# Output tiles of the first attention in pairs of both batches, in two pairs of PSUM banks

## Chip, cores and metric

One core of one Trainium2 chip runs the whole program. The metric is the device time of one execution in microseconds; the profile is one further execution of the same program, taken by the hardware profiler. TensorE, VectorE, ScalarE, GpSimd and the DMA queues run side by side and wait for each other by semaphores that the program sets by hand.

## What is computed

The program is a small network of four blocks, each added to its input after a layer norm: a gated linear attention, a quantized FFN, a second linear attention, and a mixture of experts. The change lies in the first block. Cut to what matters there:

```
B, L, D, M = 2, 1024, 256, 64
shift = silu(causal_depthwise_conv(x));  residual = shift
r, k  = split(shift @ in_proj_w.T)                       # M each
ch    = sigmoid(x @ ch_gate_w0.T @ ch_gate_w1.T + ch_gate_b1)
u     = ch * x
sel, tau = softplus(mg[..., :M]), sigmoid(mg[..., M:])   # mg = shift @ mem_gate_w.T + mem_gate_b
it_gate  = sel ** tau;  g = -sel * tau
k     = k / norm(k) * it_gate
S_t   = exp(g_t)[:, None] * S_{t-1} + k_t[:, None] * u_t[None, :]
o_t   = M ** -0.5 * (r_t @ S_t)
x     = x + o + residual * residual_weight
```

## The kernel before

The 2 x 1024 tokens are 16 tiles of 128 rows. The first attention runs in two halves `h` of 512 tokens of both batches, so a half has four chunks `j` of each batch; `J = h * CH + j` is the chunk (0 to 7) and `k = B * J + b` the tile (0 to 15). The 64 state rows of batch 0 lie on partitions 0 to 63, those of batch 1 on 64 to 127.

TensorE's order is written out by hand. For each half it makes the products of keys and queries inside a chunk (a base group `n = 0` and seven levels, each level on operands that VectorE scales in `level(h, n)`), into banks 0 to 5; VectorE gathers them into `AT`, which ends with `a_ready`. The keys are transposed, ScalarE copies them (`keys_turned`, L703), products of keys and gated inputs make the state increments in banks 6 and 7, and VectorE folds them into `S` (L1478). Then come the output tiles (L1052 to L1072): `AT` times the gated rows, 256 columns over 128 rows; for `J > 0` the queries `Rt` times the state `S`, 256 columns over the 64 rows of one batch; and two 128-wide products of `shift` with the diagonal `rwdiag` (L1066). All four add up in one bank, 4 or 5 in turn, and VectorE adds the tile to `X` (L1492), which counts `x1_ready`. A tile waits for the add of the tile two before it:

```
if k >= 2:
    pe.wait_ge(x1_ready, k - 1)
o = PS[4 + k % 2][:, 0:D]
```

Most products go through the helper `mm` (L884), so the profile puts them on one line and they are told apart by shape; a product in fp32 shows as two instructions. `keep_clock(bank, times)` issues products of `w1H` with itself whose results nobody reads; in h=1 there are 22 of them between the products of level 0 and those of level 1, four behind each later level, and 28 among the state increments.

Between the tiles of h=0 other work is queued on the same engines. TensorE makes the gate products `input_gate(4)` to `input_gate(7)` behind tiles 1 to 4, ten fp16 products each, into banks 3, 0, 1 and 2 (`GATE_BANK`). ScalarE reads them with a sigmoid (`gates(range(4, 8))`, L654, counts `ch_ready`), in its fixed order after `log_q(1)` (L641) and `key_scale(1)` (L699). GpSimd multiplies the gates into the input rows (L471, counts `u_ready`) and then converts the weights of the next blocks (L478 for `gateQ`, `upQ`, `downQ`; L483 and L484 for `qkvH`, `qkvL`, `outH`, `outL`), each as its DMA lands. VectorE's loop over `k` holds `softplus(1)` before add 2 (L1364 to L1374), `key_exponent(1)` before add 4 (L1385 to L1388), `scale_keys(1)` before add 5 (L1393, L1395), `level(1, 0)` and `level(1, 1)` before adds 6 and 7 (L1423 to L1426), and statistics for the next norm (L1408). From `n = 2` on, `level(h, n)` waits until the products of group `n - 1` are done, as it overwrites their operands:

```
if n >= 2:
    dve.wait_ge(lvl_ps, (len(LEVELS) + 1) * h + n)
```

In h=1 the transposes of the next block's rows (`turn`, L912) follow tile 13, and VectorE takes their low parts (L1401) behind add 14. The FFN (`gate_up`) starts in banks 2 to 5 after add 14 and, from its second part on, add 15.

Of the kernel before, what the change touches and what calls it, by code (L numbers as in the profile page):

```python
# [11 lines left out]
ALU = mybir.AluOpType  # L12
# [3 lines left out]
P = 128  # L16
B, L, D = 2, 1024, 256
NT = B * L // P
TB = NT // B
C = D // P  # L20
M = 64
TAPS = 4
HALF = L // 2
CH = HALF // P
# [118 lines left out]
def build(nc, x, consts, small, b1row, inT, memT, w0T, w1T, gateT, upT, downT, sdown, wqkv, wout, wg, w1, w2, out):  # L143
# [8 lines left out]
    with ctx:  # L152
# [3 lines left out]
        X = sb("X", [P, NT, D])  # L156
# [17 lines left out]
        rwdiag = sb("rwdiag", [P, C, P])  # L174
# [11 lines left out]
        XNB, XNC, XNR = (sb(f"XN{q}", [P, GT, D]) for q in "BCR")  # L186
# [28 lines left out]
        XN = cut([NT, D])  # L215
        xnT = cut([C, B, TAPS - 1 + L])
        shift = cut([C, B, L])
# [3 lines left out]
        Rt, Kt, Zt, TAU, Ut, PP, Wt, RX, T1, SEL = (cut([L]) for _ in range(10))  # L221
# [3 lines left out]
        AT = cut([2 * CH, P])  # L225
# [66 lines left out]
        PS = [psum[:, i, :] for i in range(8)]  # L292

        HID_BANK = (4, 5, 0, 1)
        GATE_BANK = (4, 5, 4, 5, 3, 0, 1, 2)
        PLACES_BANK, LOGITS_BANK = (3, 3, 3, 3), (5, 5, 5, 5)
        DEN_BANK = [(4, 2), (4, 2), (6, 7), (4, 2)]
        AO_BANK = [(6, 7, 6, 7)] * NG
# [583 lines left out]
        def _(pe):  # L882
            def mm(o, l, r, start=True, stop=True):
                return nc.tensor.matmul(o, l, r, start=start, stop=stop)  # L884
# [20 lines left out]
            def turn(n, rows, ready, ps_ready, read):  # L905

                take(0)
                take(1)
                for t in range(GT):
                    pe.wait_ge(ready, n * GT + t + 1)  # L910
                    for c in range(C):
                        ins = nc.tensor.transpose(PS[c][:, t * P:(t + 1) * P], rows[:, t, c * P:(c + 1) * P], ident)  # L912
                ins.then_inc(ps_ready, 1)
                free[0], free[1] = (read, C * n + 1), (read, C * n + 2)
# [74 lines left out]
            for h in range(2):  # L989
                cs = slice(h * HALF, (h + 1) * HALF)  # L990

                for n, span in enumerate([0] + LEVELS):
                    if n == 0:
                        pe.wait_ge(kfin, h + 1)
                        if h:
                            pe.wait_ge(a_ready, h)
                            pe.wait_ge(ch_ready, NT // 2)
                        kk, qq = Kt[:, cs], Rt[:, cs]
                    else:
                        pe.wait_ge(lvl_ready, len(LEVELS) * h + n)  # L1000
                        kk, qq = KTL[n % 2], QT[n % 2]
                    if h == 0 and n == 4:
                        pe.wait_ge(ssm_ready, 2)
                        pe.wait_ge(ch_ready, 4)
                    for b in range(B):
                        rows = slice(b * M, (b + 1) * M)
                        for j in range(CH):
                            at = j * P
                            if n <= 4:
                                for w in range(P // WIN):  # L1010
                                    w0 = at + w * WIN
                                    o = PS[3 * b + n // 4][:, (n % 4) * P + j * WIN:(n % 4) * P + (j + 1) * WIN]
                                    ins = mm(o[w * WIN:(w + 1) * WIN, :],
                                             kk[rows, w0:w0 + WIN], qq[rows, w0:w0 + WIN])
                            else:
                                for w in range(P // (2 * span)):
                                    w0 = at + w * 2 * span
                                    o = PS[3 * b + WIDE[span][0]][:, WIDE[span][1] + j * span:WIDE[span][1] + (j + 1) * span]
                                    ins = mm(o[2 * span * w:2 * span * w + span, :], kk[rows, w0:w0 + span],
                                             qq[rows, w0 + span:w0 + 2 * span])  # L1020
                    ins.then_inc(lvl_ps, 1)
                    if h == 0 and n == 4:
                        pe.wait_ge(e_u_ready, 2)
                    if h == 0 and n >= 4 or h and n >= 2:
                        keep_clock(6, 4)
                    if h and n == 1:
                        keep_clock(6, 22)

                pe.wait_ge(qk_ready, h + 1)
                if h:  # L1030
                    pe.wait_ge(kt_ready, h)
                else:
                    pe.wait_ge(e_u_ready, 2)
                for j in range(CH):
                    ins = nc.tensor.transpose(PS[7][:, j * P:(j + 1) * P], Kt[:, h * HALF + j * P:h * HALF + (j + 1) * P], ident)
                ins.then_inc(kt_ps, 1)
                pe.wait_ge(kt_ready, h + 1)
                pe.wait_ge(u_ready, NT // 4 * (h + 1))
                for j in range(CH):
                    J = h * CH + j  # L1040
                    if J < TB - 1:
                        if j == 2:
                            pe.wait_ge(wide_placed, h + 1)
                            keep_clock(5, 12 + 16 * h)
                        if J >= 2:
                            pe.wait_ge(s_ready, J - 1)
                        for b in range(B):
                            ins = mm(PS[6 + J % 2][b * M:(b + 1) * M, 0:D], KTs[:, j, b * M:(b + 1) * M],
                                     XN[:, b * TB + J, :])
                        ins.then_inc(ds_ps, 1)  # L1050
                pe.wait_ge(a_ready, h + 1)
                for j in range(CH):  # L1052
                    J = h * CH + j
                    if J:
                        pe.wait_ge(s_ready, J)
                    for b in range(B):
                        k = B * J + b
                        if k >= 2:
                            pe.wait_ge(x1_ready, k - 1)
                        o = PS[4 + k % 2][:, 0:D]  # L1060
                        js = slice(J * P, (J + 1) * P)
                        mm(o, AT[:, b * CH + j, :], XN[:, b * TB + J, :], True, False)
                        if J:
                            mm(o, Rt[b * M:(b + 1) * M, js], S[b * M:(b + 1) * M, J, :], False, False)
                        for c in range(C):
                            ins = nc.tensor.matmul(o[:, c * P:(c + 1) * P], shift[:, c, b, js], rwdiag[:, c, :], start=False,  # L1066
                                                   stop=c == C - 1)
                        ins.then_inc(o_ps, 1)
                        if k == NT - 3:
                            turn(0, XNB, b_xn, b_xn_ps, b_xl)  # L1070
                        if k in (1, 2, 3, 4):
                            input_gate(k + 3)  # L1072


            def gate_up(n, m):
# [205 lines left out]
        def _(dve):  # L1281
# [150 lines left out]
            for h in range(2):  # L1432
# [47 lines left out]
                for k in range(B * CH):  # L1480
                    j, b = divmod(k, B)
                    t = b * TB + h * CH + j
                    if h == 0 and k == 2:
                        softplus(1)
                    if h == 0 and k == 4:
                        key_exponent(1)
                    if h == 0 and k == 5:
                        scale_keys(1)
                    if h == 0 and k in (6, 7):
                        level(1, k - 6)  # L1490
                    dve.wait_ge(o_ps, B * h * CH + k + 1)
                    v(V.tensor_tensor(X[:, t, :], X[:, t, :], PS[4 + k % 2][:, 0:D], ALU.add), x1_ready)  # L1492
                    if h and k == B * CH - 2:
                        low(0, xhB, xlB, b_xh, b_xl)

                    for i in {B * CH // 2: range(2), B * CH // 2 + 1: range(2, 4), B * CH - 2: range(4, B * CH - 2),
                              B * CH - 1: range(B * CH - 2, B * CH - 1)}.get(k, ()) if h == 0 else {0: (), B * CH - 1: (k,)}.get(k, (k - 1,)):
                        bn_tile(h, i)
                    if h and k == B * CH - 2:
                        bn_tile(1, k).settle()  # L1500
                        aggregate(range(GT, 2 * GT), b_stats)
                    if h and k == 0:
                        bn_tile(0, B * CH - 1)
                        v.settle()
                        for n in (0, 2):
                            aggregate(range(n * GT, (n + 1) * GT), b_stats)
                    if h and k == CH - 1:
                        rows(0, XNB, (b_rstd, 1), b_xn, b_xn_ps)
# [295 lines left out]
```

## Time and profile before

| what | value |
|---|---|
| median of 3 runs | 594.44 us (591.39 to 597.96) |
| the profiled execution | 594.19 us |
| its span, first to last instruction | 592.2 us |
| mean granted clock of TensorE | 0.902 |
| TensorE busy | 490.8 us, 83% of the span |
| VectorE busy | 361.4 us, 61% |

The span leaves out 2.0 us of the profiled execution. Busy time is a share of the whole span, over stages of different kinds; a matmul's end is modelled, so neighbouring matmuls overlap in the table and their pitch is read from their starts.

### The profile page before, as it was taken

Reading aid. Unit: us, or ns where it says so; the run is one execution under the profiler, and the core shown is the slowest. Engines: PE = TensorE matmul, PEld = TensorE weight load, DVE = VectorE, ACT = ScalarE, POOL = GpSimd, SP = SyncE. Lnnn points to the kernel's source line nnn. Section 1 sums busy time; section 2 is a strip of 40 time slices with the busy share of each in tenths; the row PEclk is TensorE's granted clock in tenths of the full one; section 3 lists DMA queues with packets and bytes.
Section 4 is the critical chain, followed back from the end, with each engine's and each line's share of the span. In section 5 each row is a group of like instructions: output and inputs, shape, how many; then the busy total and the mean of one; then the engine's idle time right before and its main releaser. Section 6 shows DMA issues by size and latency. Waiting matters only on the chain.

```text
span 592.2 us, 10524 instructions
## 1 busy us (share of the span) xinstructions
PE 490.8 (83%) x4057; PEld 334.4 (56%) x4057; DVE 361.4 (61%) x826; ACT 250.4 (42%) x471; POOL 244.9 (41%) x164
## 2 busy tenths in 40 slices
PE   1869789899899799796954508999999999999992
PEld 1423455556345355443523506888787878788882
DVE  5996668986568979878898732534434252615220
ACT  1896613012646464562413303534435262525330
POOL 4101103340414242332373771284665738393822
PEclk9997779769989899897885658999999999999997
DMA  8000000334500000000711327281817264461322
GB/s 267 1 1 1 3 1 2 105 126 171 173 8 1 0 2 2 0 1 0 247 40 51 125 85 230 76 213 23 229 60 171 86 145 139 92 167 20 37 25 31
DMA packets 37383, 46.71 MB, mean 79 GB/s; under 512 B 3041, under 2 KB 33378, under 8 KB 37346
## 3 DMA queue, kind: packets, MB, share of 16 engines
q1 hardware_dynamic: 30050, 36.70, 19.6%
q0 software_dynamic: 7296, 9.51, 8.6%
q8 instruction: 25, 0.41, 0.3%
q14 instruction: 12, 0.10, 0.1%
HBM read 28.62 MB, written 17.58 MB: 78 GB/s over the span
## 4 chain that ended last, share of the span: by engine, by line
PE 60%; DVE 22%; ACT 6%; issue 4%; POOL 4%; DMA 2%; SPq 0%; DVEq 0%; POOLq 0%
PE psum L884 56%; POOL xdisp L524 3%; DVE arena L1535 3%; PE psum L1066 1%; PE psum L1239 1%; DVE arena L1530 1%; DVE XNB L374 1%; DVE arena L1532 1%; PE psum L912 1%; DVE st L1292 1%; DVE arena L1542 1%; DVE arena L1540 1%; DVE XNC L374 1%; DVE arena L1426 1%; DMA X<-in_x 1%
## 5 line engine op out<-in xcount | busy, mean ns | idle before, releaser
L884 PE MATMUL psum<-arena 128*128 128x256 f16 (+6 forms) x2680 | 253.3, 265 | 10.5 <-DVE arena L1424 3.8
L884 PEld LDWEIGHTS psum<-arena 128*128 128x128 f16 (+5 forms) x2680 | 190.9, 107 | 60.3 <-issue 10.6
L1742 DVE SCALAR_TENSOR_TENSOR arena<-psum,arena 128x320 f16<-128x320 f32 x128 | 62.9, 491 | 140.4 <-ACT arena L862 140.1
L550 POOL TENSOR_TENSOR arena<-arena 128x2048 f16<-128x2048 f32 x14 | 63.0, 4519 | 77.5 <-DVE arena L1753 77.5
L862 ACT ACTIVATE arena<-psum 128x320 f16<-128x320 f32 x128 | 56.0, 437 | 40.9 <-PE psum L884 37.4
L559 POOL DMA_INDIRECT out<-arena x40 | 62.3, 1558 | 23.3 <-ACT arena L871 13.7
L871 ACT ACTIVATE arena<-psum,arena 128x256 f32<-128x256 f32 x40 | 19.0, 474 | 84.4 <-PE psum L884 84.4
L491 POOL TENSOR_TENSOR arena<-arena 128x512 f16<-128x512 f32 (+1 forms) x24 | 28.0, 1172 | 56.1 <-ACT arena L748 56.1
L524 POOL DMA_INDIRECT xdisp<-arena x32 | 36.0, 1126 | 23.3 <-DVE arena L1644 14.6
L884 PE MATMUL psum<-w1H 128*128 128x256 f16 x130 | 23.8, 349 | 17.2 <-POOL ones L523 17.2
L884 PE MATMUL psum<-downQ,arena 128*128 128x256 f16 x192 | 29.9, 308 | 7.5 <-DVE X L1564 5.5
L471 POOL TENSOR_TENSOR arena<-arena 128x512 f32<-128x512 f32 x4 | 5.6, 1426 | 70.6 <-ACT arena L654 70.6
L855 ACT COPY arena<-psum 128x512 f16<-128x512 f16 x40 | 23.2, 581 | 20.7 <-PE psum L1239 20.5
L884 PEld LDWEIGHTS psum<-downQ,arena 128*128 128x128 f16 x192 | 18.3, 108 | 20.0 <-DVE X L1564 8.2
L884 PEld LDWEIGHTS psum<-w1H 128*128 128x128 f16 x130 | 14.5, 120 | 22.8 <-issue 18.4
L499 POOL TENSOR_TENSOR arena<-arena 128x512 f32<-128x512 f32 x8 | 12.6, 1569 | 33.7 <-DVE arena L1540 33.7
L1522 DVE SCALAR_TENSOR_TENSOR arena<-psum,SM,arena 128x512 f32<-128x512 f32 (+1 forms) x24 | 17.6, 744 | 14.4 <-ACT arena L742 12.5
L582 ACT ACTIVATE lnv<-mv,K 128x4 f32<-128x4 f32 x16 | 4.7, 296 | 49.3 <-DVE mv L1287 48.9
L742 ACT ACTIVATE arena<-psum,SM 128x512 f32<-128x512 f32 (+1 forms) x24 | 16.2, 686 | 15.9 <-PE psum L884 15.9
L884 PE MATMUL psum<-outH,arena 128*128 128x256 f16 x64 | 16.6, 350 | 5.9 <-POOL arena L506 5.0
L884 PE MATMUL psum<-xhB,gateQ 128*128 128x512 f16 (+1 forms) x48 | 18.4, 383 | 2.2 <-DVE arena L1522 1.8
L923 PE MATMUL psum<-K,arena 128*128 128x128 f32 x32 | 6.7, 386 | 15.8 <-DMA b_s<-in_b1row 13.0
(209 smaller groups left out, 841.6 us busy)
## 6 DMA issues: line engine op xcount, KB each, us to landing
arena<-in_w SPq DMA_DIRECT2D x16, 1024.0 KB, 5.5
xdisp<-ZR SPq DMA_DIRECT2D x40, 130.0 KB, 2.1
arena<-xdisp SPq DMA_DIRECT2D x7, 650.0 KB, 5.4
X<-in_x SPq DMA_DIRECT2D x4, 512.0 KB, 6.4
out<-X SPq DMA_DIRECT2D x4, 512.0 KB, 6.8
WST<-in_downT SPq DMA_DIRECT2D x1, 768.0 KB, 4.7
WST<-in_wqkv SPq DMA_DIRECT2D x1, 768.0 KB, 4.3
WST<-in_gateT SPq DMA_DIRECT2D x1, 704.0 KB, 6.0
```

The lines of the kernel that those rows point to most:

```text
L491: g(nc.gpsimd.tensor_tensor(hL[0:rows, m, :], HF[0:rows, m, :], hH[0:rows, m, :], ALU.subtract), hl_ready)
L524: nc.gpsimd.indirect_dma_start(xdisp, bass.IndirectOffsetOnAxis(IDX[:, k, t:t + 1].bitcast(U32), 0), ROWS32[:, t, :], None).then_inc(dispa ...
L550: g(nc.gpsimd.tensor_tensor(lo[:, par], stage, hi[:, par], ALU.subtract), done)
L559: nc.gpsimd.indirect_dma_start(out, bass.IndirectOffsetOnAxis(DIDX[:, e, s:s + 1].bitcast(U32), 0), YS[:, s, :], None, compute_op=ALU.add) ...
L742: a(nc.scalar.activation(SGt[0:rows, m % 2, :], PS[2 + m % 2][0:rows, :], ACT.Silu, scale=SM[0:rows, S_SG + m:S_SG + m + 1]), silu_ready)
L855: a(nc.scalar.copy(XDT[:, par, :, s * P:(s + 1) * P], PS[s % 2][:, 0:C * P].bitcast(F16).rearrange("p (q n) -> p q n", n=P)), xd_ready)
L862: a(nc.scalar.activation(FH[:, f, u * CW:(u + 1) * CW], PS[2 + 2 * (f % 2) + u][:, 0:CW], ACT.Relu), fh_ready)
L871: a(nc.scalar.activation(YS[:, s, :], PS[6 + s % 2][:, 0:D], ACT.Copy, scale=GW[:, s:s + 1]), y_ready)
L884: return nc.tensor.matmul(o, l, r, start=start, stop=stop)
L1522: v(V.scalar_tensor_tensor(HF[0:r, m, :], PS[4 + m % 2][0:r, :], SM[0:r, S_SU + m:S_SU + m + 1], SGt[0:r, m % 2, :], ALU.mult, ALU.mult), ...
L1535: v(V.tensor_tensor_scan(KSS[:, c], decay, PK[:, c], 0.0 if new else KSC[:, c], ALU.mult, ALU.add))
L1742: v(V.scalar_tensor_tensor(FL[:, f, us], PS[2 + 2 * (f % 2) + u][:, 0:CW], 0.0, FH[:, f, us], ALU.max, ALU.subtract), fl_ready)
```

## The change

Both batches' tiles of a chunk are made together. The order inside a pair is: the two `AT` products, the two half-row products of `Rt` and `S` next to each other, then the diagonal products of batch 0 and of batch 1. Even chunks use banks 4 and 5, odd chunks banks 2 and 3, so a pair waits for the adds of the pair two before it (`x1_ready` at `2 * (J - 1)`). As banks 2 and 3 are taken, gates 4 to 7 move to banks 0, 1, 0, 1; gates 6 and 7 wait for the sigmoid of gates 4 and 5. Gate 4 follows pair 0, gates 5 and 6 pair 1, gate 7 pair 2. After the last pair of h=0 TensorE waits for all eight adds. VectorE's adds read the new banks and are otherwise as they were.

```diff
-        GATE_BANK = (4, 5, 4, 5, 3, 0, 1, 2)
+        GATE_BANK = (4, 5, 4, 5, 0, 1, 0, 1)
+        OUT_BANK = ((4, 5), (2, 3))
...
                 for j in range(CH):
                     J = h * CH + j
+                    js = slice(J * P, (J + 1) * P)
+                    out_of = [PS[OUT_BANK[J % 2][b]][:, 0:D] for b in range(B)]
                     if J:
                         pe.wait_ge(s_ready, J)
+                    if J >= 2:
+                        pe.wait_ge(x1_ready, B * (J - 1))
                     for b in range(B):
-                        k = B * J + b
-                        if k >= 2:
-                            pe.wait_ge(x1_ready, k - 1)
-                        o = PS[4 + k % 2][:, 0:D]
-                        js = slice(J * P, (J + 1) * P)
-                        mm(o, AT[:, b * CH + j, :], XN[:, b * TB + J, :], True, False)
-                        if J:
-                            mm(o, Rt[b * M:(b + 1) * M, js], S[b * M:(b + 1) * M, J, :], False, False)
+                        mm(out_of[b], AT[:, b * CH + j, :], XN[:, b * TB + J, :], True, False)
+                    if J:
+                        for b in range(B):
+                            rows = slice(b * M, (b + 1) * M)
+                            mm(out_of[b], Rt[rows, js], S[rows, J, :], False, False)
+                    for b in range(B):
                         for c in range(C):
-                            ins = nc.tensor.matmul(o[:, c * P:(c + 1) * P], shift[:, c, b, js], rwdiag[:, c, :], start=False,
-                                                   stop=c == C - 1)
+                            ins = nc.tensor.matmul(out_of[b][:, c * P:(c + 1) * P], shift[:, c, b, js], rwdiag[:, c, :],
+                                                   start=False, stop=c == C - 1)
                         ins.then_inc(o_ps, 1)
-                        if k == NT - 3:
-                            turn(0, XNB, b_xn, b_xn_ps, b_xl)
-                        if k in (1, 2, 3, 4):
-                            input_gate(k + 3)
+                    if J == TB - 2:
+                        turn(0, XNB, b_xn, b_xn_ps, b_xl)
+                    for m in {0: (4,), 1: (5, 6), 2: (7,)}.get(J, ()):
+                        if m >= 6:
+                            pe.wait_ge(ch_ready, m - 1)
+                        input_gate(m)
+                if h == 0:
+                    pe.wait_ge(x1_ready, NT // 2)
...
-                    v(V.tensor_tensor(X[:, t, :], X[:, t, :], PS[4 + k % 2][:, 0:D], ALU.add), x1_ready)
+                    v(V.tensor_tensor(X[:, t, :], X[:, t, :], PS[OUT_BANK[j % 2][b]][:, 0:D], ALU.add), x1_ready)
```

## Rows read from the trace of the kernel before

**Rows 1.** The page, part 1: busy us (share of the span) and instructions of each engine.

```profile
PE 490.8 (83%) x4057; PEld 334.4 (56%) x4057; DVE 361.4 (61%) x826; ACT 250.4 (42%) x471; POOL 244.9 (41%) x164
```

**Rows 2.** Chain of waits, half h=0: start us, us, what, instructions.

```profile
85.69 0.85 PE psum L884 x2
86.54 0.85 PE psum L1066 x4
87.39 2.58 PE psum L884 x14
...
100.28 0.04 DVE X L1492
...
106.46 0.42 DVE X L1492
...
109.03 0.42 DVE X L1492
...
112.44 0.42 DVE arena L1423
```

**Rows 3.** Timeline 60 to 118 us: start us, us, engine, line, operation, idle before.

```profile
93.32 0.95 DVE L1492 TENSOR_TENSOR X<-X,psum 128x256 f32<-128x256 f32 x2
...
95.64 0.69 DVE L1388 SCALAR_TENSOR_TENSOR arena<-XNC,arena 128x512 f32<-128x512 f32 x1
...
96.37 0.72 ACT L699 ACTIVATE arena<-arena,K 128x512 f32<-128x512 f32 x1 [2.30 <-DVE arena L1388]
...
97.07 0.42 DVE L1492 TENSOR_TENSOR X<-X,psum 128x256 f32<-128x256 f32 x1 [0.73 <-PE psum L1066]
...
97.11 1.28 ACT L654 ACT_TABLE_LOAD   x1
...
98.40 1.09 ACT L654 ACTIVATE arena<-psum 128x512 f32<-128x512 f32 x2
...
100.28 0.42 DVE L1492 TENSOR_TENSOR X<-X,psum 128x256 f32<-128x256 f32 x1 [0.81 <-PE psum L1066]
```

**Rows 4.** Timeline of GpSimd, 56 to 135 us.

```profile
99.07 2.75 POOL L471 TENSOR_TENSOR arena<-arena 128x512 f32<-128x512 f32 x2 [35.70 <-ACT arena L654]
101.78 2.86 POOL L471 TENSOR_TENSOR arena<-arena,XNB 128x512 f32<-128x512 f32 x2
104.62 1.53 POOL L478 TENSOR_SCALAR gateQ<-WST 128x1408 f16<-128x1408 int32 x1
...
123.92 3.10 POOL L484 TENSOR_TENSOR qkvL<-WST,qkvH 128x1536 f16<-128x1536 f32 x1
```

**Rows 5.** Timeline of VectorE, 85 to 131 us.

```profile
102.03 1.48 DVE L1424 TENSOR_TENSOR arena<-arena 128x256 f32<-128x256 f32 x1
...
125.00 3.06 DVE L1467 COPY arena<-arena 32x256 f32<-32x256 f32 x4
```

**Rows 6.** Timeline of TensorE (PE), 75 to 90 and 102 to 123 us.

```profile
78.08 1.08 PE L884 MATMUL psum<-arena 128*64 128x256 f32 x8 [0.68 <-ACT arena L703]
...
82.59 2.24 PE L884 MATMUL psum<-arena 128*64 128x256 f32 x10 [2.01 <-DVE arena L1475]
...
103.57 1.31 PE L884 MATMUL psum<-arena 64*32 64x32 f32 x128
104.82 2.58 PE L884 MATMUL psum<-w1H 128*128 128x256 f16 x22
```

**Rows 7.** Busy time by stretch: us, then PE, PEld, DVE, ACT, POOL, clock, DMA.

```profile
82.00:84.00 2.00, 1.41 (x9) 0.62 (x10) 1.58 (x5) 0.00 (x0) 0.00 (x0) 0.99 0.00 0
84.00:86.00 2.00, 2.00 (x8) 1.74 (x8) 0.65 (x2) 0.00 (x0) 0.00 (x0) 0.50 0.00 0
86.00:88.00 2.00, 2.00 (x11) 1.33 (x9) 0.71 (x3) 0.00 (x0) 0.00 (x0) 0.65 0.00 0
```

**Rows 8.** Chain of waits, half h=1.

```profile
131.77 0.64 PE psum L1066 x4
132.41 1.06 PE psum L884 x4
...
143.53 0.42 DVE X L1492
```

## The prediction, made before the change was run

> **What bounds the kernel now.** I read the page first: TensorE is the busiest engine, but 83% is a mean over stages of different limits [rows 1], so I went to the stage the diff touches, the output tiles of the first attention: half h=0 from about 83 to 103 us, half h=1 from 130 to 145. The chain of waits there [rows 2] shows TensorE alternating gate products and output tiles from 87.39 to 100.25. At 100.28 VectorE takes over and is followed without a break through the h=1 levels to 112.44 and beyond. So h=0 ends on VectorE's queue, and whatever delays an add in that queue delays everything behind it. In h=1 the chain is TensorE alone, tile after tile, until the add at 143.53 [rows 8].
>
> The timeline of VectorE and ScalarE [rows 3] shows what sits between the adds. Adds 2 and 3 run at 93.32, behind softplus(1); key_exponent(1) ends at 95.64 + 0.69 = 96.33; ScalarE answers with key_scale(1) at 96.37, loads a table at 97.11, and only at 98.40 starts the gates 4 to 7, two in 1.09 us. VectorE had waited 0.73 us for add 4 and 0.81 us for add 5: the only slack in this part of its queue.
>
> **The change part by part.** *The gate banks.* This is the part that I expect to decide. Gates 6 and 7 now share banks 0 and 1 with gates 4 and 5, so input_gate(6) waits until ScalarE has read gate 4. ScalarE works in order and gate 4 stands behind key_scale(1), which waits for VectorE's key_exponent(1). By rows 3 gate 4 is read at 98.40 + 1.09/2, about 98.95, and nothing in the change brings that forward: adds 0 and 1 end when they did (the first a little later, the second the same), so softplus(1) starts at the same 87.8. What is queued behind the wait on TensorE is tile pair J=2, and VectorE's add 4 waits for that pair.
>
> TensorE until then: gate 4 starts at 87.39; ten gate products and the four of an attention tile take 2.58, the four alone 1.06 [rows 2, 8], so a gate costs 1.5 and a whole tile 1.06 + 0.64 = 1.70. Pair J=1 and gate 5 need 3.4 + 1.5 less what pairing saves: done near 93.3. It then stands idle until 99.0, about 5.7 us.
>
> *Price of the pair.* At half clock a 256-wide product of 128 rows takes 0.85, and so do the two 128-wide ones [rows 2], with no gap; at full clock that is 0.43 each. A tile with its half-row product should stream in 3 x 0.43 = 1.28 but takes 1.70, so going to 64 rows and back costs 0.42 a tile, and the pair does it once, not twice: 0.42 saved. Whether the two half-row products also overlap no row shows. Bounds: nothing, or one whole product, 0.43. The nearest row has column halves side by side, four products of 256 columns (eight instructions, as each fp32 product is two) in 1.08 instead of 4 x 0.43 [rows 6], 0.31 a pair; I take 0.25. So a pair takes 3.40 - 0.67 = 2.73. The Trainium skill, TensorEngine Tiling (Array Packing), Overview, gives up to 2x for contractions of 64 or fewer; by that the overlap would be the 0.43 and the result 0.7 us lower.
>
> *Add 4.* From 99.0, at full clock: gate 1.5, two products 0.86, the half-row pair with its changes 1.03, the first tile's diagonal 0.43: add 4 at 102.8. But the clock: after a 2.01 us idle [rows 6] TensorE's granted clock fell to 0.50 in 84 to 86 us and was back inside 86 to 88 (0.65) [rows 7], that is the 1.2 GHz level, then 2.4. Idle is nearly three times longer here, so I take the half level for the gate (2.6) and the two products (1.7), full after: 104.7. All at half: 106.0. Against 97.07 [rows 3] that is +7.6 (bounds +5.7 to +8.9).
>
> *Add 5* followed 100.28 - 97.07 = 3.21 later; less 0.81 of idle it follows 2.40 later, at 107.1.
>
> *Add 6.* Before, add 5 to add 6 took 6.18 [rows 2], because the four operations of level(1,0) ran one by one between GpSimd operations [rows 4]: the second took 1.48 [rows 5] where an undisturbed level and its neighbours add up to 2.57 (add 6 to add 7) [rows 2]. Now GpSimd multiplies gates 4 to 6 while VectorE stands still, and only gate 7 and gateQ, the last two operations, still meet level(1,0): 2.57 + 2 x 1.1 = 4.8, add 6 at 111.9. If they miss it too, 109.7.
>
> *Add 7 and the new last wait.* 2.57 later, 114.4, ending at 114.8. New: TensorE waits for all eight adds before the h=1 products, which used to start at 103.57, before VectorE had finished level(1,0) [rows 6]. They take 1.31 at full clock, some 1.9 at half. Behind them stand 22 filler products, 2.58 with the last one's tail [rows 6], which lay beside VectorE's work and cost nothing. Now they stand between level 0's products and level 1's, and VectorE's level(1,3) may not start before the latter (half of the 1.31) have landed. Cover gone: the fillers cost 2.4 at full, 4.8 at half clock. Mixed as above (half for the products and part of the fillers), level(1,3) starts at 114.8 + 1.8 + 3.5 + 0.65, about 120.7, where it started at 112.44 [rows 2]: **+8.3**. Bounds: everything full and no GpSimd collision, 115.1 (+2.7); everything half, 123.8 (+11.3).
>
> *GpSimd's weight conversions.* They are moved by gate 7 alone, about +4, while VectorE is moved by +8. qkvL, 3.10 us long, used to block the L1467 copies (3.06 for 4) [rows 4, 5], beside which the 28 fillers of h=1 ran. Its 4 us earlier place, relative to VectorE, is the end of the levels, where nothing hides it. Bounds 0 (it falls on copies out of PSUM) and 3.6 (qkvH on a level as well, 1.1); I take +1.2, a third of it: the conversions have to meet the last level or the two scalings behind it, the only operations there that read nothing but SBUF, and a shift of their own length decides.
>
> *h=1.* Pairs J=4 to 6 save 3 x 0.67 = 2.0. The chain leaves TensorE at tile 14's add (143.53), for the low parts, the statistics, ScalarE and its table load [rows 8]. In a pair tile 14 also waits for tile 15's first product (0.43) and half-row product (0.2): +0.6. Net **-1.4**; bounds -2.1 and, with no saving at all, +0.9. The four banks themselves bring nothing here: the adds already waited for TensorE, not TensorE for the adds. In h=0 pairing is free or idle.
>
> The Trainium skill, TensorEngine Tiling (Array Packing), Gotcha 1, speaks against the change: different row tiles need different PSUM banks, so row tiling raises PSUM pressure. Here that is the gate banks.
>
> **Sum.** 8.3 + 1.2 - 1.4 = +8.1 us. The profiled execution took 594.19 (span 592.2 and 2.0 around it), 0.25 under the median of 594.44, so: 594.2 + 8.1 = **602.3**. No later stage absorbs it; the next work is the FFN behind h=1, moved as a whole.
>
> **The rivals.** (1) *The clock holds and GpSimd misses the levels.* Then the delay at level(1,3) is 2.7 to 4.5 and h=1 gives 1.4 back: 597. For it: in 82 to 84 us, right after an idle, the clock was still at 0.99 [rows 7]; against it: TensorE stands still twice for about 5 us. 0.24. (2) *The gates are read in time: faster.* If gate 4 were read before TensorE needs bank 0 (near 93.3), pair J=2 would be ready before key_exponent(1) ends, the 0.73 and 0.81 us of waiting vanish, and h=1 gives 1.4: 591.3. It decides at 94.5: later than that, the second idle is back. Against it is ScalarE's order, 98.40 in rows 3. 0.05. (3) *No side-by-side gain.* If the half rows run in turn with their changes as costly as before, h=1 costs +0.9 instead of -1.4: 604.6. For it: no row shows 64-row halves overlapping. 0.20. (4) *GpSimd's long conversion hits the unhidden operations*: +3.6 instead of +1.2: 604.7. 0.15.
>
> **How the numbers follow.** The forecast has 0.36, the rivals the rest. About 1%, 5.9 us, is what a measurement of this kernel can tell from no change, so slower means above 600.3. The forecast's own spread of 2 to 3 us puts five sixths of it there, with all but a little of (3) and (4) and a sliver of (1): 0.68. Within 1%: 0.27, mostly (1). Faster by over 1%: 0.05, from (2) and noise. The range leaves out (2) and the far ends, 595.5 to 608.
>
> **What would show each step.** Right: TensorE idle some 5 us before gate 6; ScalarE's gates in two pairs, apart; add 4 near 104.7, waiting on L1066's products; granted clock 0.50 at its restart; the 22 fillers after 114, and VectorE waiting for TensorE before level(1,3); h=1's pairs 2.7 apart instead of 3.4. The forecast is wrong if gate 4 is read before 97, if the clock stays at 1.00 through 100 to 120, or if later stages take back the shift.

## The result and the profile after

The changed kernel takes 602.63 us (median of 8 runs, 600.52 to 606.77) against 595.24 (8 runs): ratio 1.0138, 95% interval 1.0108 to 1.0168, slower by about 8.2 us (6.4 to 10.0). The two medians alone differ by 7.4.

The page, part 1: TensorE is busy for 4 us less than before [rows 1] in a span of 601.2 us, 9.0 longer.

```profile
PE 486.9 (81%) x4057; PEld 333.0 (55%) x4057; DVE 360.2 (60%) x826; ACT 250.5 (42%) x471; POOL 243.2 (40%) x164
```

In this execution softplus(1), the first operation after adds 0 and 1, starts at 90.01, and at 87.77 in the kernel before. Those 2.24 us lie ahead of all that was changed: the products of the state increments, which come before pair 0, already start at 80.59 where they started at 78.08 [rows 6]. So below I count from softplus(1). Chain of waits of the changed kernel, h=0 (answers to rows 2):

```profile
89.67 0.04 DVE X L1499
...
101.08 5.50 PE psum L885 x18
106.58 0.90 PE psum L1069 x4
...
107.50 0.04 DVE X L1499
...
116.59 0.43 DVE X L1499
...
117.06 5.90 PE psum L885 x183
...
123.06 0.43 DVE arena L1430
```

Before, the chain left TensorE at 100.28 and came back to it only behind the levels, at 119.16. Now it goes back twice in between: to gate 6 and pair 2 from 101.08 until add 4 at 107.50, and to the base products, the fillers and level 0's and 1's products from 117.06 until level(1,3) at 123.06. ScalarE and VectorE show what the first return waits for (answers to rows 3):

```profile
99.14 1.28 ACT L655 ACT_TABLE_LOAD   x1
100.43 1.08 ACT L655 ACTIVATE arena<-psum 128x512 f32<-128x512 f32 x2
103.76 0.60 ACT L655 ACTIVATE XNB<-psum 128x512 f32<-128x512 f32 x1 [2.24 <-PE psum L885]
```
```profile
107.50 0.42 DVE L1499 TENSOR_TENSOR X<-X,psum 128x256 f32<-128x256 f32 x1 [9.14 <-PE psum L1069]
109.82 0.41 DVE L1499 TENSOR_TENSOR X<-X,psum 128x256 f32<-128x256 f32 x1
```

The gates no longer come four in a row: the third waits 2.24 us for TensorE, and VectorE stands still for 9.14 us in front of add 4. TensorE's own timeline has both idles, and the fillers (answers to rows 6):

```profile
101.08 0.39 PE L885 MATMUL psum<-b1H,ones 1*128 1x256 f16 x1 [5.66 <-ACT arena L655]
...
117.06 1.75 PE L885 MATMUL psum<-arena 64*32 64x32 f32 x128 [5.05 <-DVE X L1499]
118.74 3.52 PE L885 MATMUL psum<-w1H 128*128 128x256 f16 x22
```

The granted clock by stretch (last columns: clock, DMA share, GB/s; answers to rows 7):

```profile
96.00:98.00 2.00, 0.00 (x0) 0.00 (x0) 1.93 (x4) 0.32 (x1) 0.00 (x0) 0.70 0.00 0
98.00:100.00 2.00, 0.00 (x0) 0.00 (x0) 0.36 (x1) 1.58 (x2) 0.00 (x0) 0.50 0.01 4
...
104.00:106.00 2.00, 2.00 (x8) 1.12 (x6) 0.00 (x0) 0.36 (x1) 1.26 (x1) 0.50 0.00 0
106.00:108.00 2.00, 2.00 (x14) 1.31 (x10) 0.49 (x2) 0.00 (x0) 0.00 (x0) 0.74 0.04 8
...
114.00:116.00 2.00, 0.00 (x0) 0.00 (x0) 1.99 (x6) 0.00 (x0) 0.00 (x0) 0.50 0.91 276
...
120.00:122.00 2.00, 2.00 (x17) 1.67 (x15) 0.41 (x1) 0.00 (x0) 0.00 (x0) 0.82 0.75 254
```

After each idle TensorE works on at a granted clock of 0.50, the 1.2 GHz level: until some point in 106 to 108, and until one in 120 to 122. Then GpSimd's conversions and what VectorE does beside them (answers to rows 4 and 5):

```profile
129.55 1.63 POOL L484 CAST qkvH<-WST 128x1536 f16<-128x1536 f32 x1 [4.40 <-DMA WST<-in_wqkv]
129.77 1.68 DVE L1432 TENSOR_TENSOR arena<-arena 128x256 f32<-128x256 f32 x1
...
131.26 3.14 POOL L485 TENSOR_TENSOR qkvL<-WST,qkvH 128x1536 f16<-128x1536 f32 x1
131.49 3.19 DVE L1433 TENSOR_TENSOR arena<-arena 128x256 f32<-128x256 f32 x1
...
139.79 1.18 DVE L1474 COPY arena<-arena 32x256 f32<-32x256 f32 x4
```

Two operations of the last level, 0.42 us each in the level ahead of it, take 1.68 and 3.19, and each ends 0.27 or 0.28 us after the conversion beside it. The copies that qkvL met before (3.06 in rows 5) now take 1.18. Last, the chain of h=1 (answers to rows 8):

```profile
147.03 1.50 PE psum L885 x8
148.53 1.09 PE psum L1069 x8
...
155.26 0.42 DVE X L1499
```

A pair takes 2.59 where two tiles took 3.40. The same positions in all kernels, each in us from the start of softplus(1), taken from VectorE's timeline of the profiled execution ("keys scaled" is the end of the second scaling behind the last level, all others are starts; e1 to e10 are the experiments below):

| kernel | add 4 | add 7 | level(1,3) | keys scaled | add 8 | add 14 | ratio to before |
|---|---|---|---|---|---|---|---|
| before | 9.30 | 21.26 | 24.67 | 33.45 | 44.67 | 55.76 | 1 |
| changed | 17.49 | 26.58 | 33.05 | 46.00 | 56.61 | 65.25 | 1.0138 |
| e1 gates late | 8.28 | 19.54 | 27.43 | 40.25 | 51.70 | 60.34 | 1.0012 |
| e2 end wait late | 17.26 | 26.34 | 29.60 | 38.51 | 50.47 | 59.10 | 1.0055 |
| e3 both | 8.27 | 19.53 | 22.03 | 32.13 | 44.72 | 53.35 | 0.9942 |
| e4 pairs in h=1 only | 9.28 | 21.28 | 24.71 | 33.50 | 45.08 | 53.71 | 0.9962 |
| e5 halves apart | 19.21 | 30.73 | 38.57 | 51.23 | 63.53 | 74.62 | 1.0282 |
| e6 no fillers | 17.17 | 26.24 | 30.10 | 39.25 | 51.71 | 60.34 | 1.0082 |
| e7 conversion held | 17.45 | 26.53 | 32.98 | 41.78 | 51.55 | 60.75 | 1.0041 |
| e8 e3, halves first | 8.27 | 19.54 | 22.01 | 31.95 | 44.24 | 52.87 | 0.9980 |
| e9 e8, conversion held | 8.27 | 19.60 | 21.98 | 31.93 | 44.28 | 52.91 | 0.9952 |
| e10 h=1, halves apart | 9.29 | 21.25 | 24.53 | 33.45 | 46.86 | 57.94 | 0.9987 |

Add 14 is 9.5 us late in the changed kernel, the span 9.0: 9.5 and the 2.24 ahead of it, less 2.7 behind it. From add 14 to its end this execution took 445.9 us, that of the kernel before 448.6, and those of e1 to e10 446.2 to 450.2. So a ratio says what a change cost, and the table where. The profiled execution of e1 was the slowest of its twelve (599.33 us, median 596.44), so its row is later than its ratio says.

### The profile page after: what moved, and what is told of

It reads as the page before. It is cut to its first block, busy times and chain, and to the rows that moved or that the text cites. A ratio compares the mean times of both kernels' runs of the same rounds, so it can differ in the third digit from the quotient of the medians.

```text
span 601.2 us, 10524 instructions
## 1 busy us (share of the span) xinstructions
PE 486.9 (81%) x4057; PEld 333.0 (55%) x4057; DVE 360.2 (60%) x826; ACT 250.5 (42%) x471; POOL 243.2 (40%) x164
## 4 chain that ended last, share of the span: by engine, by line
PE 59%; DVE 25%; ACT 6%; issue 4%; POOL 3%; DMA 1%; SPq 0%; DVEq 0%; ACTq 0%; POOLq 0%
PE psum L885 54%; POOL xdisp L525 3%; DVE arena L1537 2%; DVE arena L1542 2%; PE psum L1246 1%; PE psum L913 1%; PE psum L1069 1%; DVE XNB L375 1%; DVE X L1571 1%; DVE arena L1539 1%; DVE arena L1433 1%; DVE st L1299 1%; DVE arena L1547 1%; DMA X<-in_x 1%; DVE arena L1549 1%
## 5 line engine op out<-in xcount | busy, mean ns | idle before, releaser
L885 PE MATMUL psum<-arena 128*128 128x256 f16 (+6 forms) x2680 | 249.2, 267 | 13.4 <-DVE X L1499 5.1
L885 PE MATMUL psum<-downQ,arena 128*128 128x256 f16 x192 | 27.3, 289 | 7.9 <-DVE X L1571 6.0
L885 PE MATMUL psum<-arena,K 128*128 128x512 f32 x20 | 14.2, 809 | 10.2 <-DVE arena L1549 6.2
```

## Experiments

My theory: two waits cost the time, the one in front of gate 6 and the one for all eight adds with the fillers behind it; GpSimd's conversions add to it; the pairs of h=1 give some back, by the neighbourhood of the half rows. Rivals: one wait alone, the pairs themselves, the clock, the banks.

**e1, gates 6 and 7 behind pair 3.**

```diff
-                    for m in {0: (4,), 1: (5, 6), 2: (7,)}.get(J, ()):
+                    for m in {0: (4,), 1: (5,), 3: (6, 7)}.get(J, ()):
```

> The changed kernel, with gates 6 and 7 made behind pair 3 instead of behind pairs 1 and 2; the bank waits stay. Theory (the gate wait in front of pair 2 and the wait for all eight adds are the cost, the pairs of h=1 the gain): pair 2 is ready before key_exponent(1) ends, add 4 follows it at once (about 1 us after its start instead of 9), add 5 does not wait; the eight adds end as in the kernel before or 1 us sooner, the 22 fillers still stand in the way (2 to 3 us), h=1 gives 2.5 back: ratio to the kernel before 0.996 to 1.002. Rival (the wait at the end of h=0 alone is the cost): add 4 was only moved within slack, so the ratio stays at 1.010 or above. Rival (the pairs themselves, their bunched adds and later first tile, are the cost): 1.01 as well, with no idle of TensorE in h=0.

Measured 1.0012 (0.9977 to 1.0048). Add 4 comes 1.0 us sooner than in the kernel before, add 7 1.7 sooner, as the theory has it, so the gate wait was no matter of slack, and the pairs in h=0 cost nothing up to there. What is left is the end wait: level(1,3) is late again, by 2.8. Behind it qkvH and qkvL meet the two scalings, which take 1.83 and 3.57 us in this execution where 0.69 and 0.68 are free of them, so the scaled keys are 6.8 late.

**e2, the end wait moved behind the products of levels 0 to 2.** The base group and the first three levels write banks 0 and 3 alone; with the odd pairs of h=0 in banks 1 and 2 and the gates in 0 and 3, nothing there waits for an add.

```diff
-        GATE_BANK = (4, 5, 4, 5, 0, 1, 0, 1)
-        OUT_BANK = ((4, 5), (2, 3))
+        GATE_BANK = (4, 5, 4, 5, 0, 3, 0, 3)
+        OUT_BANK = (((4, 5), (1, 2)), ((4, 5), (2, 3)))
...
                         pe.wait_ge(lvl_ready, len(LEVELS) * h + n)
+                        if h and n == 4:
+                            pe.wait_ge(x1_ready, NT // 2)
...
-                if h == 0:
-                    pe.wait_ge(x1_ready, NT // 2)
```

> The changed kernel with gates 4 to 7 in banks 0, 3, 0, 3 and the odd pairs of h=0 in banks 1 and 2, so that the wait for all eight adds moves from the base products of h=1 to the products of level 3; the gate wait stays. Theory: add 4 is as late as in the changed kernel (8 us), add 7 5 us late, but the products and the 22 fillers run beside VectorE again, so level(1,3) is 5 us late instead of 8.4, GpSimd's conversions are late by about as much as VectorE and collide as in the kernel before, h=1 gives 2.5 back: ratio 1.003 to 1.007. Rival (the gate wait alone is the cost): 1.012 to 1.016, as the changed kernel. Rival (the end wait alone): below 1.000.

Measured 1.0055 (1.0033 to 1.0078). Add 4 is as late as in the changed kernel, but level(1,3) is 4.9 late, not 8.4, and from its start to the scaled keys it takes 8.9 instead of 12.95: qkvH starts 1.45 us behind the scaled keys, so qkvH and qkvL miss the levels.

**e3, both edits.**

> Both edits: gates 6 and 7 behind pair 3, and the wait for the eight adds moved to the products of level 3. Theory: neither wait is left, add 4 and add 5 lose their 0.73 and 0.81 us of waiting, h=1 gives 2.5: ratio 0.991 to 0.996, faster than the kernel before. Rival (the pairs are the cost): 1.005 or more. Rival (the waits cost only by the half clock after the idles): the clock stands at full through h=0 and the ratio is the same 0.99, so this run does not tell that rival apart; the granted clock where pair 2 starts in the others does.

Measured 0.9942 (0.9913 to 0.9972), 589.83 us: faster than both kernels. So the gate wait costs 0.0113 (e2 less e3), the end wait 0.0070 (e1 less e3), by the intervals each to within 0.004 or 0.005; together 0.0183, and the changed kernel stands 0.0196 above e3. What the conversions add when they meet the last level or the scalings is part of these differences; e7 takes it by itself.

**e4, pairs in h=1 only**, h=0 as in the kernel before (the edit: the old loop body for h=0, the new one under `if h:`).

> The kernel before in h=0 (single tiles, gates in banks 3, 0, 1, 2, no wait at the end), pairs as in the changed kernel in h=1 only. Theory: pairs 2.6 us apart instead of 2 x 1.70, tile 14's add about 2 us sooner after tile 8's start than before: ratio 0.995 to 0.998. Rival (no side-by-side gain, and tile 14 behind tile 15's products): 1.000 to 1.002.

Measured 0.9962 (0.9938 to 0.9987). From add 8 to add 14 it takes 8.63 us instead of 11.09.

**e10, the same with the halves apart.**

```diff
                         for b in range(B):
+                            rows = slice(b * M, (b + 1) * M)
                             mm(out_of[b], AT[:, b * CH + j, :], XN[:, b * TB + J, :], True, False)
-                        for b in range(B):
-                            rows = slice(b * M, (b + 1) * M)
                             mm(out_of[b], Rt[rows, js], S[rows, J, :], False, False)
```

> The kernel before in h=0, pairs in h=1 only, with each half-row product behind its own batch's first product. Theory (the neighbourhood is the whole gain): pairs 3.4 us apart as two single tiles were, tile 14's add 0.5 to 1 us later after add 8 than in the kernel before: ratio 1.000 to 1.003, against 0.996 with the halves side by side. Rival (the four banks bring a part): pairs under 3.2 apart, below 1.000.

Measured 0.9987 (0.9966 to 1.0008): no different from before, a little under my figure. Chain of waits of e4, then of e10, the second pair of h=1:

```profile
133.45 1.09 PE psum L1068 x8
134.53 1.50 PE psum L885 x8
```
```profile
134.45 1.09 PE psum L1067 x8
135.54 2.31 PE psum L885 x8
```

The four first products of a pair take 1.50 side by side and 2.31 apart, while the diagonal products stay at 1.09; add 8 to add 14 takes 11.08 apart, as before. The two ratios lie within each other's noise, this stretch does not: the banks and the pairing bring nothing, the neighbourhood is all of it. TensorE's timeline shows why. Here is a half-row product with the one behind it in the kernel before (131.15 to 131.8), then the two of a pair in the changed kernel (145.32 to 145.9):

```profile
131.07 0.70 PE L884 MATMUL psum<-arena 64*128 64x256 f32 x2
131.70 0.38 PE L1066 MATMUL psum<-rwdiag,arena 128*128 128x128 f32 x1
```
```profile
145.24 0.70 PE L885 MATMUL psum<-arena 64*128 64x256 f32 x4
145.87 0.38 PE L1069 MATMUL psum<-rwdiag,arena 128*128 128x128 f32 x1
```

From the first start to that of the diagonal product it is 0.63 us, for one half-row product (two instructions) and for two (four instructions) alike: the second runs wholly beside the first.

**e5, the halves apart in the changed kernel** (the edit of e10 in both halves).

> The changed kernel, with each half-row product straight behind its own batch's first product, so that the two are no longer next to each other; pairs, banks and waits stay. Theory (the gain of h=1 comes from going to 64 rows and back once a pair, and from the overlap of the two halves): the pairs of h=1 stand about 3.2 us apart or more instead of 2.6, tile 14's add comes 2 to 2.5 us later, ratio 1.016 to 1.019 against 1.014 of the changed kernel. Rival (the gain comes from the four banks or from bunching, not from the neighbourhood): spacing stays at 2.6 and the ratio at 1.014.

Measured 1.0282 (1.0251 to 1.0313), far above the figure. From add 8 to add 14 it takes 11.09 instead of 8.64, 2.45 more, as expected; the rest is lost in h=0, where I had expected nothing. Stretches of e5, then VectorE's add 6 in it:

```profile
98.00:100.00 2.00, 2.00 (x9) 1.05 (x8) 0.00 (x0) 0.04 (x1) 1.77 (x2) 0.50 0.00 0
...
106.00:108.00 2.00, 2.00 (x10) 0.56 (x9) 1.97 (x5) 0.00 (x0) 0.00 (x0) 0.50 0.00 0
...
112.00:114.00 2.00, 2.00 (x6) 1.35 (x7) 0.00 (x0) 0.00 (x0) 0.43 (x1) 0.50 0.30 28
```
```profile
114.36 0.42 DVE L1498 TENSOR_TENSOR X<-X,psum 128x256 f32<-128x256 f32 x1 [3.15 <-PE psum L1068]
```

In the changed kernel the clock was back during 106 to 108; here it stays at 0.50 through pairs 2 and 3, so add 6 waits 3.15 us for pair 3, where it had not waited at all. Why it stayed down in this one is not shown.

**e6, no 22 fillers in the changed kernel** (`keep_clock(6, 22)` taken out; nothing reads their results).

> The changed kernel without the 22 filler products between level 0 and level 1 of h=1. Theory: the wait for the eight adds stays, but level(1,3) starts some 3 us sooner (5 us late instead of 8.4), and with that VectorE and GpSimd are late by about the same, so that the conversions of the qkv weights miss the last level again (4 us): ratio 1.003 to 1.008. Rival (the fillers pay for themselves by the clock that they hold): the granted clock is at half through the levels and the products take back what the fillers leave: 1.012 or more.

Measured 1.0082 (1.0051 to 1.0114), at the edge of the figure. Level(1,3) comes 2.95 us sooner than in the changed kernel and the conversions miss the last level: the scaled keys come 6.75 sooner. TensorE then works through the levels at a granted clock of 0.50, and add 8 is only 4.9 sooner. Taking the fillers out leaves add 14 1.2 us later than taking them off the path (e2); the ratios of the two do not tell them apart.

**e7, GpSimd's conversions held in the changed kernel.**

```diff
                 pool.wait_ge(stage_in, 16 * (n + 4))
+                pool.wait_ge(a_ready, 2)
```

> The changed kernel, with GpSimd's conversions of the qkv and output weights held until VectorE has gathered AT of h=1. Theory: the last level and the two scalings behind it take 2.9 us instead of 6.9, all else as in the changed kernel: ratio 1.005 to 1.009. Rival (the 6.9 us are not GpSimd's doing): they stay, and the ratio is 1.014.

Measured 1.0041 (1.0017 to 1.0066), below my figure. Up to level(1,3) it is the changed kernel to 0.1 us; the scaled keys come 4.2 sooner. The last level's third and fourth operation in e7, VectorE's timeline, and where qkvH went:

```profile
125.44 0.42 DVE L1433 TENSOR_TENSOR arena<-arena 128x256 f32<-128x256 f32 x1
125.89 0.42 DVE L1434 TENSOR_TENSOR arena<-arena 128x256 f32<-128x256 f32 x1
```
```profile
133.96 1.46 POOL L485 CAST qkvH<-WST 128x1536 f16<-128x1536 f32 x1 [12.68 <-DVE arena L1464]
```

0.42 each instead of 1.68 and 3.19, with nothing changed but GpSimd's turn: the collision is shown. It costs the changed kernel 0.0097 by the ratios (to within 0.004), 4.5 us at add 14 in the table.

**e8, e3 with the half rows first and batch 0's tile finished before batch 1's.**

```diff
-                    for b in range(B):
-                        mm(out_of[b], AT[:, b * CH + j, :], XN[:, b * TB + J, :], True, False)
                     if J:
                         for b in range(B):
                             rows = slice(b * M, (b + 1) * M)
-                            mm(out_of[b], Rt[rows, js], S[rows, J, :], False, False)
+                            mm(out_of[b], Rt[rows, js], S[rows, J, :], True, False)
                     for b in range(B):
+                        mm(out_of[b], AT[:, b * CH + j, :], XN[:, b * TB + J, :], J == 0, False)
                         for c in range(C):
```

> The version without either wait (gates 6 and 7 behind pair 3, the wait for the eight adds at level 3), with the two half-row products first in a pair and then batch 0's tile to its end before batch 1's begins. Theory: pairs stay 2.6 us apart, and tile 14's add comes by one product (0.4 us) sooner after its pair's start: ratio 0.991 to 0.996, not to be told from the 0.994 of that version except in the trace. Rival (putting the half rows first costs a change more a pair): pairs 2.8 apart.

Measured 0.9980 (0.9950 to 1.0011), not to be told from e3 by its ratio; in the trace adds 8 and 14 both come 0.48 sooner, the pairs stay 2.59 apart.

**e9, e8 with the conversions held** (`pool.wait_ge(qk_ready, 2)` at the place of e7's line).

> The version without either wait and with the half rows first, and GpSimd's conversions of the qkv and output weights held until VectorE has scaled the keys of h=1, so that they run beside copies out of PSUM instead of the L1474 copies (3.98 us where 1.18 are free of them). Theory (GpSimd's turn still costs 2 us there): the stretch from the scaled keys to add 8 shortens by 1.5 to 2 us, ratio 0.988 to 0.995. Rival (the 28 fillers end no sooner than the copies, so nothing is gained): 0.994 to 0.998, as without the hold.

Measured 0.9952 (0.9926 to 0.9978). GpSimd and VectorE in e9:

```profile
121.54 1.46 POOL L485 CAST qkvH<-WST 128x1536 f16<-128x1536 f32 x1 [4.37 <-DMA WST<-in_wqkv]
122.54 4.39 DVE L1474 COPY arena<-arena 32x256 f32<-32x256 f32 x4
```

qkvH starts when its DMA lands, after the keys were scaled, so the wait held nothing and the copies still take 4.39. So the run does not decide between the two theories. It is e8 once more, and the two together put that version at 0.995 to 0.998.

## Why the prediction was right, and where it was off

The direction, the size (+8.1 forecast, about +8.2 measured) and the mechanism stand. But two terms of the sum were mis-sized, in opposite directions: measured in the profiled execution it comes to 9.5 at add 14. That 8.1 lies so close to the ratio's 8.2 is partly luck. By the prediction's steps, in us after softplus(1):

- *The gate wait.* TensorE was to stand idle for 5.7 us and stood 5.66; add 4 was to be 7.6 late and was 8.2. The half-row pair ran at half clock too, where I had put it at full. e2 and e3 show that this wait alone costs 0.0113 of the time; how much of that is the idle and how much the lower clock behind it, no run separates.
- *Adds 5 and 6.* 6.8 and 5.4 late were forecast, 7.3 and 5.3 measured: the old idle is gone, and GpSimd's gates 4 to 6 ran while VectorE stood still.
- *The end wait and the fillers.* Level(1,3) was to be 8.3 late and was 8.4; the fillers take 3.5 as estimated. e2 and e6 take 3.45 and 2.95 of it away.
- *GpSimd's conversions: mis-sized.* I took +1.2 between 0 and 3.6. The scaled keys are 12.55 late, 4.15 more than level(1,3): qkvH and qkvL both hit the last level, the two together beyond my bound. 0.6 came back before add 8, as the L1474 copies ran free. e7 confirms the cause. The fault was to weigh two collisions as chance, though the two shifts, +4 for GpSimd and +8 for VectorE, were already worked out (qkvH starts 4.9 later, level(1,3) 8.4); placing the rows by them puts both conversions into the last level and the scalings behind it. The Trainium skill, SBUF — State Buffer, SBUF: two separate sides, has a VectorE operation with two SBUF inputs and a GpSimd operation that reads SBUF take a shared pair of ports by an exclusive lock, the first to start for its whole instruction. Here the trace agrees: the 3.19 us operation starts 0.23 behind qkvL and ends 0.28 behind it.
- *The pairs of h=1: mis-sized.* I took 0.67 a pair; it is 0.81 (2.59 for 3.40). I had put 0.42 of it on one change of rows less and 0.25 on the overlap. By the starts shown with e10 the overlap is a whole half-row product, 0.63, and what is left for one change less is 0.18. Add 14 comes 2.18 after its pair's first product (153.08 in the chain) where it came 1.74 after its tile's (141.79): 0.44 of delay, not 0.6. So -2.0 instead of -1.4. The Trainium skill, TensorEngine Tiling (Array Packing), Overview, says up to 2x for 64 rows, and the trace agrees: two such products take the 0.63 us of one. The estimate that I had worked out from it, 0.43 a pair, would give 0.54 more over three pairs, not the 0.7 that stands there.

In all 8.4 + 3.1 - 2.0 = 9.5 at add 14: add 8 is 11.9 late, of which 0.44 is the pair's later first tile and belongs to the last term, and 3.1 is what the conversions leave behind the 8.4. Rival 1, a clock that holds, is out by the 0.50 of two stretches; rival 2 by the gates' 100.43, 98.2 in the times of the kernel before; rival 3 by e4 and e10. Rival 4, the long conversion on unhidden work, happened, beside the forecast rather than instead of it.

## What to carry to other kernels

When an edit takes banks from a neighbour, follow the neighbour's reader through its own engine's order: here ScalarE's gate 4 stood behind an operation that VectorE's queue released late, and the new wait put that whole loop between two adds. A wait put in front of cheap filler work puts the filler on the path as well. When two engines are shifted by different amounts, place their long operations again by the two shifts; what used to meet hidden work can land on the path. The useful part, the half rows as neighbours, needs none of the waits: with the gates behind the last pair and the odd pairs in banks that the next products don't write, the kernel runs at 0.994 (0.991 to 0.997).

## What was not expected of the hardware

Two fp32 products over 64 rows each, on the two halves of the rows and into two banks, overlap wholly when they are neighbours in the queue: the two take the 0.63 us of one, and the four first products of a pair take 1.50 us instead of 2.31. With another product between them, as in e10, nothing of this is left. And e5's 0.81 a pair of extra TensorE work in h=0 came out as 6.9 us at add 8, while the granted clock stayed at 0.50 for the two pairs behind the idle; how much of it the clock accounts for is not shown.
